# Layer one of a two-layer transformer in one block, with the value projection and half of the output projection among the heads

**Trace summary.** One profiled execution on the slowest core, in us unless ns is written; L12 is line 12 of the kernel. 1 busy time (PEld: TensorE's weight loads), 2 busy tenths in 40 slices (PEclk: granted clock), 3 DMA queues, 4 the chain that ended last, 5 costly groups with the idle time before them and its releaser, 6 DMA issues. The chain is left out here.

```text
span 807.9 us, 9792 instructions; the slowest of 8 cores (791.4 to 807.9 us)
## 1 busy us (share of the span) xinstructions
PE 702.4 (87%) x3662; PEld 576.8 (71%) x3662; DVE 559.5 (69%) x752; ACT 453.1 (56%) x542; POOL 363.3 (45%) x251
## 2 busy tenths in 40 slices
PE   0569779999999999999999967789959888889985
PEld 0348567788888888888888856778958755558974
DVE  2877666599999999989898646766614366454556
ACT  2464456689999999899999224132301144452321
POOL 3375016778877777876666407400000054440110
PEclk9859979999999999999999989899977877777899
DMA  8993133276676777767777203535597085015301
GB/s 222 327 277 109 53 98 110 91 195 190 190 195 198 193 185 203 192 176 199 211 200 197 106 0 102 175 129 194 187 227 154 21 203 148 34 51 195 99 32 53
DMA packets 41170, 123.63 MB, mean 153 GB/s; under 512 B 5249, under 2 KB 10657, under 8 KB 39586
## 3 DMA queue, kind: packets, MB, share of 16 engines
q1 hardware_dynamic: 40482, 120.87, 52.9%
q10 hardware_dynamic: 640, 2.13, 1.0%
HBM read 115.61 MB, written 7.34 MB: 152 GB/s over the span
## 5 line engine op out<-in xcount | busy, mean ns | idle before, releaser
L704 PE MATMUL ffn_ps<-xT,nf_w 128*128 128x512 f32 x1032 | 237.4, 392 | 7.0 <-PEq L337 4.7
L704 PEld LDWEIGHTS ffn_ps<-xT,nf_w 128*128 128x128 f32 x1032 | 195.4, 190 | 48.9 <-issue 8.1
L293 POOL TENSOR_TENSOR nf_w<-stage,nf_w 128x1024 fp32r<-128x1024 f32 x65 | 156.5, 2407 | 5.2
L291 POOL CAST nf_w<-stage 128x1024 fp32r<-128x1024 f32 x65 | 67.6, 1040 | 123.0 <-PE ffn_ps L704 55.1
L721 PE MATMUL ffn_ps<-ffn_inter,nf_w 128*128 128x512 f32 x528 | 120.1, 389 | 0.0
L263 ACT ACTIVATE ffn_ramps<-nf_code 128x1024 f32<-128x1024 int32 x118 | 115.5, 1012 | 0.0
L721 PEld LDWEIGHTS ffn_ps<-ffn_inter,nf_w 128*128 128x128 f32 x528 | 99.1, 188 | 20.5
L1167 POOL TENSOR_SCALAR_AFFINE_SELECT at_prob<-at_prob 128x512 f32<-128x512 f32 x32 | 20.2, 637 | 167.5 <-ACT at_prob L1108 167.0
L272 DVE SCALAR_TENSOR_TENSOR ffn_ramps<-nf_below,ffn_ramps 128x1024 f32<-128x1024 f32 x59 | 72.3, 1225 | 24.6 <-ACT ffn_ramps L263 24.5
L1024 PE MATMUL qkv_ps<-xT,wide 128*128 128x256 f32 (+1 forms) x384 | 73.1, 356 | 13.8 <-DVE wide L945 13.8
L1024 PEld LDWEIGHTS qkv_ps<-xT,wide 128*128 128x128 f32 x384 | 64.2, 208 | 22.5 <-issue 8.9
(11 more groups left out here) (162 smaller groups left out, 882.3 us busy)
## 6 DMA issues: line engine op xcount, KB each, us to landing
nf_code<-in_codes SPq DMA_DIRECT2D x65, 512.0 KB, 5.1
nf_scale<-in_scales SPq DMA_DIRECT2D x130, 256.0 KB, 4.2
stage<-in_qkv_w SPq DMA_DIRECT2D x10, 1024.0 KB, 8.1
k<-between_k SPq DMA_DIRECT2D x24, 256.0 KB, 9.8
l_m_raw<-in_attn_mask SPq DMA_DIRECT2D x8, 512.0 KB, 12.5
l_w_raw<-in_attn_w SPq DMA_DIRECT2D x8, 512.0 KB, 9.2
between_k<-o_rows SPq DMA_DIRECT2D x16, 256.0 KB
stage<-in_o_w SPq DMA_DIRECT2D x8, 512.0 KB, 7.4
```

The costliest lines, as they stand in the source:

```text
L291: self.nc.gpsimd.tensor_copy(slot[:, HI, :], self.value(u)).then_inc(self.w_hi, 1)
L293: self.nc.gpsimd.tensor_tensor(slot[:, LO, :], self.value(u), slot[:, HI, :].bitcast(F32), ALU.subtract).then_inc(self.w_lo, 1)
L704: mm = nc.tensor.matmul(ps[:, m, :], w[:, u % weights.W_SLOTS, wa, kt * P:(kt + 1) * P], xT[:, wb, kt, :], start=(kt == 0 and (wa, wb) == ...
```

**Old kernel.**

| what | value |
|---|---|
| time, median of 3 runs | 808.09 us (807.23 to 814.21) |
| profiled execution, its own time | 809.65 us |
| span of the slowest core | 807.9 us |
| TensorE matmul busy (PE) | 702.4 us, 87% |
| VectorE (DVE), ScalarE (ACT), GpSimd (POOL) busy | 69%, 56%, 45% |
| head loads, keys: 24 transfers, 256.0 KB each | 9.8 us median from issue to landing |
| head loads, queries: 24 transfers, 128.0 KB each | 9.3 us |
| a value weight unit, 1024.0 KB | 8.1 us |

**Task.**

```python
x = layernorm(x + L0_attn(x))          # untouched
x = layernorm(x + L0_ffn(x))           # untouched
q, k, v = x @ wq, x @ wk, x @ wv       # (4, 512, 1024), 32 heads of 32
q, k = rotary(q), rotary(k)
probs = softmax(causal(q @ k.T / sqrt(32)))
x = layernorm(x + (probs @ v) @ wo)
result = x @ W.T + b
w = softmax(sum((x @ Wq.T) * (x @ Wk.T)) / sqrt(32))   # over 8 experts
x = layernorm(x + result + combine(w, x @ A.T, B))     # rank 16 for each expert
```

**Patch.** The three blocks become one function, `layer_one`. Only unit 8 of the values is projected ahead of the heads; head i of the first 24 gets 12 projection matmuls (half of a 128x256 product). Second scores of the later two key tiles are computed for the second query tile alone and share one PSUM bank with value products. Head loads are issued ahead of the value units 10 and 11. The output weights are split at heads 24 to 31 by ScalarE and VectorE, and 48 of the 96 output-projection matmuls run before the last outputs. The expert weights take over the memory of the keys once the heads are done.

```diff
 sync:
+                for n in range(HEAD_SLOTS):
+                    load_heads(sp, n, q_out, k_out, q_sb, k_sb, maxima.loaded[n])
+                for u in range(QK_UNITS + 2, UNITS):
+                    load_unit(u)
+                for p in range(2):
+                    load_piece(p)
...
 scalar:
+                def exponentials(i):
+                    act.wait_ge(k_ready, i + 1)
+                    if i >= PROBS:
+                        act.wait_ge(group_out, (i - PROBS) // FOUR + 1)
+                    e = prob[:, i % PROBS]
+                    a.activation(e[:, 2], psum[:, 4, 0:OWN].rearrange("p (k t) -> p k t", k=2), ACT.Exp).then_inc(late_ready, 1)
+                    a.activation(e[:, 0:2], psum[:, 2 + i % 2, :].rearrange("p (k n t) -> p n k t", k=2, n=2),
+                                 ACT.Exp).then_inc(exp_ready, 1)
+                for m in range(TILES):
+                    take_v(m)
+                maxima.place(act, 0)
+                split_hi(QK_UNITS + 2)
+                for i in range(HEADS):
+                    if i % 2 and i < V_HEADS:
+                        take_v(TILES + i // 2)
+                    exponentials(i)
...
+                    if i == GROUP:
+                        split_hi(UNITS - 1)
+                    if i >= V_HEADS:
+                        piece_part(i - V_HEADS)
+                head_part(HEADS // FOUR - 2)
+                head_part(HEADS // FOUR - 1)
+                for p in range(QHK, LIN):
+                    piece_part(p)
...
 vector:
+                for f in range(HEADS // FOUR - 2, HEADS // FOUR):
+                    head_outputs(f)
+                    head_rest(f)
+                for p in range(QHK, LIN):
+                    piece_rest(p)
+                add_o(0)
+                tile_lo(0)
+                add_o(1)
...
 tensor:
+                def project_v(m, kts):
+                    g, t = divmod(m, TILES)
+                    u = QK_UNITS + g
+                    if kts[0] == 0:
+                        if t == 0:
+                            pe.wait_ge(unit_lo, 2 * u + 2)
+                        if m >= 2:
+                            pe.wait_ge(v_taken, m if m > TILES else m - 1)
+                    for kt in kts:
+                        for wa, wb in PASSES:
+                            mm = nc.tensor.matmul(ps_v(m), xT[:, wa, kt, t * P:(t + 1) * P],
...
+                def v_chunk(i):
+                    if i < V_HEADS:
+                        project_v(TILES + i // 2, range(i % 2 * KT // 2, (i % 2 + 1) * KT // 2))
...
-                    for t in range(TILES):
-                        m = nc.tensor.matmul(ps_k[:, i % 2, t, :], k_i[:, t * P:(t + 1) * P], q_i, start=True, stop=True)
+                    for t in range(2):
+                        nc.tensor.matmul(psum[:, 2 + i % 2, t * OWN:(t + 1) * OWN], k_i[:, t * P:(t + 1) * P], q_i,
+                                         start=True, stop=True)
+                    if i:
+                        pe.wait_ge(late_ready, i)
+                    else:
+                        pe.wait_ge(v_taken, TILES)
+                    for t in range(2, TILES):
+                        m = nc.tensor.matmul(psum[:, 4, (t - 2) * P:(t - 1) * P], k_i[:, t * P:(t + 1) * P], q_i[:, P:OWN],
+                                             start=True, stop=True)
...
+                every = range(KT)
+                project_v(0, every)
+                project_v(1, every)
+                for i in range(HEADS_PER_LOAD):
+                    maxima.scores(pe, i)
+                project_v(2, every)
+                for i in range(HEADS_PER_LOAD, GROUP):
+                    maxima.scores(pe, i)
+                project_v(3, every)
+                maxima.turn(pe, 0)
+                v_chunk(0)
+                for i in range(GROUP, AHEAD):
+                    maxima.scores(pe, i)
+                for i in range(HEADS):
+                    second_scores(i)
+                    if i + AHEAD < HEADS:
+                        maxima.scores(pe, i + AHEAD)
+                    if i:
+                        v_chunk(i)
+                    if (i + AHEAD) % GROUP == GROUP - 1 and i + AHEAD < HEADS:
+                        maxima.turn(pe, (i + AHEAD) // GROUP)
+                    if i > FOUR:
+                        outputs((i - 1) // FOUR - 1, (i - 1) % FOUR)
+                    if i > V_HEADS and i - V_HEADS - 1 < 5:
+                        project_o(0, (0, 1), i - V_HEADS - 1)
...
+                outputs(HEADS // FOUR - 2, TILES - 1)
+                project_o(0, (0, 1), 5)
+                for t in range(TILES):
+                    outputs(HEADS // FOUR - 1, t)
+                for kt in range(6):
+                    project_o(1, (0,), kt)
+                project_o(0, (0, 1), 6)
+                project_o(0, (0, 1), 7).then_inc(o_ready, 1)
+                for kt in range(4, KT):
+                    project_o(1, (1,), kt)
+                project_o(1, (0,), 6)
+                project_o(1, (0,), 7).then_inc(o_ready, 1)
+                turn(0)
                 experts(0)
```

More of the change, by code:

```diff
@@ L860, in project_qkv @@
         table_loaded, row_loaded, rows_filled = sem("table_loaded"), sem("row_loaded"), sem("rows_filled")
[L861 to L864, removed]
+        unit_loaded = [sem(f"unit_loaded{s}") for s in range(2)]
+        unit_hi, unit_lo = sem("unit_hi"), sem("unit_lo")
@@ L865, in project_qkv @@
+        qk_ready, rotated, out_hi, out_lo = (sem(n) for n in ("qk_ready", "rotated", "out_hi", "out_lo"))
         stored = [sem(f"stored{s}") for s in range(2)]
+        v_done, v_taken = sem("v_done"), sem("v_taken")
+        ones_filled, kept, late_ready = sem("ones_filled"), sem("kept"), sem("late_ready")
+        k_ready, exp_ready, group_out, inv_ready, head_ready, head_hi, head_lo = (
+            sem(n) for n in ("k_ready", "exp_ready", "group_out", "inv_ready", "head_ready", "head_hi", "head_lo"))
@@ new lines, in layer_one @@
+        piece_loaded = [sem(f"piece_loaded{s}") for s in range(STAGES)]
+        bias_loaded, piece_hi, piece_lo = sem("bias_loaded"), sem("piece_hi"), sem("piece_lo")
+        o_ready, o_added = sem("o_ready"), sem("o_added")
+        x_turned, x_hi, x_lo = sem("x_turned"), sem("x_hi"), sem("x_lo")
+        r_ready, scores_ready, chain, weights_ready, weighed = (
+            sem(n) for n in ("r_ready", "scores_ready", "chain", "weights_ready", "weighed"))
+        h_turned, h_hi, h_lo, y_ready, half_sum, sum_ready, out_stored = (
+            sem(n) for n in ("h_turned", "h_hi", "h_lo", "y_ready", "half_sum", "sum_ready", "out_stored"))
@@ L866, in project_qkv @@
+        ln_o = LayerNorm(nc, ctx, "l1_ln", o_added, OWN_N)
+        ln = LayerNorm(nc, ctx, "lora_ln", sum_ready, OWN_N, ln_o)
+        r = [x[:, t, :] for t in OWN_TILES]
         tokens = lambda u: OWN if u < QK_GROUPS else SEQ
-        raw_half = lambda u, half: w_raw[:, u % 2, half * KT * P:(half + 1) * KT * P]
+        unit_half = lambda u, half: raw_unit[:, u % 2, half * KT * P:(half + 1) * KT * P]
         w_half = lambda u, comp, half: w[:, u % 2, comp, half * KT // 2:(half + 1) * KT // 2].rearrange("p k a i -> p (k a i)")
-        V_STEPS = QK_GROUPS * TILES
@@ L878, in project_qkv @@
+        pieces += [(ap["lora_b"], b[:, HI, :], b[:, LO, :])]
+        pieces += [(ap["lin_w"][kt], lin(HI, kt), lin(LO, kt)) for kt in range(KT // 2, KT)]
+        width = lambda p: N_QHK if QHK <= p < LIN else D
         with nc.Block() as block:
@@ L894, in _ @@
                             sp.dma_start(dst[comp, u % QK_GROUPS, :, ab],
-                                         o[:, u % 2, comp, ab, 0:tokens(u)].bitcast(F32)).then_inc(stored[u % 2], 16)
-                for u in range(QK_UNITS + 2, UNITS):
-                    load(u)
+                                         rows[:, u % 2, comp, ab, 0:tokens(u)].bitcast(F32)).then_inc(stored[u % 2], 16)
                 for s in range(2):
@@ L918, in outputs @@
                         n = tokens(u)
[L919 to L924, removed]
+                        a.copy(rows[:, u % 2, HI, ab, 0:n], rot[:, 2 * ab, 0:n]).then_inc(out_hi, 1)
@@ new lines, in head_part, with piece_part @@
+                def head_part(f):
+                    act.wait_ge(head_ready, f + 1)
+                    a.copy(oT[:, HI, f, :], o[:, f % 2, :]).then_inc(head_hi, 1)
+                def piece_part(p):
+                    act.wait_ge(piece_loaded[p % STAGES], 16 * (p // STAGES + 1))
+                    if p == 0:
+                        act.wait_ge(v_done, QK_GROUPS * TILES)
+                    if p == QHK:
+                        act.wait_ge(k_ready, HEADS)
+                    if p == LIN:
+                        act.wait_ge(o_ready, OWN_N)
+                    a.copy(pieces[p][1], raw[:, p % STAGES, 0:width(p)]).then_inc(piece_hi, 1)
@@ new lines, in tile_hi, with expert_weights, h_part @@
+                def tile_hi(n):
+                    act.wait_ge(x_turned, n + 1)
```

(195 more changed lines are left out.)

499 lines of the change are left out of this document (136 added, 363 removed).

**Effect.** New time over old: 1.0103, so slower.

| | before | changed |
|---|---|---|
| time, median of 20 runs each | 805.76 us | 813.07 us |
| ratio to before, 95% interval | | 1.0103 (1.0078 to 1.0128) |
| span of the slowest core in the profile | 807.9 us | 812.0 us |
| TensorE matmul busy | 702.4 us, 87% | 686.9 us, 85% |

The kernel became slower by 1%. One thing has to be known to read the numbers: the trace of before fell on an execution in which cores 0 to 3 were granted a lower TensorE clock (median 0.912, against 0.946 on cores 4 to 7), and on the two chips of the experiments, which granted about 0.87, four cores lagged behind the others in most executions, so traces are compared core by core, mostly on core 6, and the times of the experiments are medians of all executions, set beside kernels that ran on the same chip.

A forecast was written before the change was run, and what follows sets the result against it. Layer one was taken as bound by TensorE, with the change moving idle time: start 573 us, heads near 620, outputs' end 727, experts 751, then a 55 us tail, giving 806 us; range 794 to 817.

The forecast's parts named there:

- Units ahead of the heads: Before the heads: two value products fill the wait instead of eight; heads start near 620 us, 24 us earlier.
- the late load of unit 10: Ahead of the first exponential: ScalarE splits unit 10, which loads behind five groups of heads, at about 618 us.
- The heads: Stretch of the heads: 103 us of work with value products and half the output projection, plus 4 for shared-bank waits.
- Behind the heads: Last outputs to experts: 13 us for expert weights' low parts on VectorE, then 10.5 for norm, turn and split.
- The tail: From the experts' start to the kernel's end: claimed to stay at 55 us.
- 727 instead of 721: End of the heads' outputs, in us: forecast for the changed kernel against the kernel before.
- 751 instead of 753.1: Start of the expert products, in us: forecast for the changed kernel against the kernel before.
- the gain of the clock: In the heads: the granted TensorE clock of 0.76 should rise with denser work; no size in us given.
- an even balance: Whole of layer one: most of the heads' gain is given back ahead of and behind them; within 1% had 0.46.
- the start at 573 us: End of units 0 to 7, ahead of layer one's heads: claimed at 573 us in either order.
- The rival for a slower kernel: Around the heads: unit 10 and shared-bank waits cost several us more each, clock falls in both gaps: 818; over 1% slower 0.22.

**Why the prediction was wrong.**

**Main cause of the measured outcome.** The kernel became slower, 813.07 us against 805.76, because the change moved TensorE's work into the heads and left TensorE standing on both sides of them. Ahead of the heads only two of sixteen value products were left to fill the wait for the first head loads: 16.0 us of standing instead of 9.7. Behind the output projection TensorE waits 8.1 us for the norm and 2.4 for the split of the normalized rows, since VectorE first forms the low parts of eight expert weights that the 26 us projection used to cover. Against that the waits at the turns (6.9 to 1.1 us) and the block's start (3.5 us) went; the net is 11.1 us more of standing on a core compared in both traces. Undone on another chip: putting the first addition between the fourth and fifth expert weight took the changed kernel from 855.28 to 849.6 us, and the wait for the norm from 7.8 to 2.6; running four more value products in the wait as well took it to 845.05, level with the kernel before (844.24) within an interval of 0.6% either way.

**Units ahead of the heads.** The prediction put the first heads at 20 us after the first value product and the second scores at 47; they came at 22.0 and 48.8. It was right that the earlier head loads would not come early enough for two products. It counted eight products ahead of the first heads in the kernel before; the trace has seven (168 matmuls), which changes nothing in its sum. It named the late load of unit 10, a weight of the values, as what holds the start; ScalarE did wait 3.8 us for that unit, but TensorE's own last wait there was for the placed maxima, 2.6 us.

**The heads.** 103 us of work and 4 of waits were forecast, 107.8 were measured, with 102.7 busy. The waits at the turns shrank to 1.1 us, where the forecast had them gone.

**Behind the heads.** 13 us for the expert weights, then 10.5 for norm, turn and split, 24 in all from the last outputs to the experts: measured 12.6 to the addition and 23.5 in all. The tail was forecast at 55 us and took 52.2.

**The step that failed** is the other side of the balance: what the kernel before takes from the first value product on. The forecast of 806 us is 233 us from the first value product to the end, and the changed kernel took 232.3. But "727 instead of 721" and "751 instead of 753.1" set it against the slowest core of the trace of before, which had been granted a clock of 0.76 in the heads, and the prediction read this low clock as a loss that denser work would win back. The same trace spoke against that: in a dense value product ahead of the heads that core was granted 0.81 and took 3.37 us, where core 6 was granted 1.00 and took 3.04, so the missing clock was not for want of dense work. On core 6 the old heads were granted 0.95 and took 69.2 us instead of 77.1, outputs ended 138.3 us after the first value product instead of 148.2, and the whole stretch to the end took 220.3 us instead of 234.9. Against that core the same sum would have shown a loss of 12 to 13 us, and against the mean of all eight cores (226.3) one of 6 to 7; the median time grew by 7.3. So what the prediction called the gain of the clock was already there on other cores, and an even balance was in truth a loss; "slower by over 1%" had been given 0.22.

The figure of 806 us itself has a second term at fault, the start at 573 us. On the core from which the prediction reasoned, the stretch from there to the end did shrink by 2 us, from 234.9 to 232.8, as forecast; but in the trace of the changed kernel that core began it at 579.3 us and ended last, at 812.0. The eight cores began it at 570.0 to 579.3 us and took 230.9 to 234.9 us for it, so the core that began last ended last.

**The rival for a slower kernel** named the wait for unit 10, the PSUM bank that scores and value products share, and the clock in the new gaps, 818 us. The shared bank was no part of it: the waits for the exponentials came to 1.3 us in all. The clock was: granted 0.69 and 0.68 in the two stages ahead of the heads and 0.67 in the wait behind them. In the two value products right behind the wait for the heads it was 0.55 and 0.53, and they took 4.96 and 5.15 us there, on core 6, instead of 3.04.

The Trainium skill, page "TensorE: Matmul & The Clock Gate", part 1, says that the array is held at 1.2 GHz unless it has been busy, with 2.4 GHz as the other level. The trace agrees: a value product right behind the 16 us wait and the thinly spread first scores took 4.96 us, one in dense work 3.04.

**What to carry to other kernels.**

Before work is moved to where an engine has room, ask what that work was hiding where it stood: here value products hid part of the wait for the head loads, and the output projection hid eight subtractions on VectorE, so both waits came into the open. When a large in-order block is merged, look at the instruction that the next stage needs first and put it ahead of those that are needed later; a change of order in a few lines was worth 5.7 us. And before a sum is set against one core of a trace, compare the same stage on all of them: the slowest core was granted 0.76 in the heads and took 77 us for them, where another was granted 0.95 and took 69. Which core is the slowest also depends on when each begins the stage, and that spread over 9 us here.

**What the runs showed of the hardware.**

VectorE's steps of one column with two tensor inputs (scalar_tensor_tensor, tensor_tensor) took 1.46 us instead of 0.16 while GpSimd ran subtractions of 128x640, each ending 0.02 us after a GpSimd instruction ended; steps with one tensor input (0.15 us) were not held up. The Trainium skill, page "SBUF — State Buffer", section "Who interferes with whom", says that an instruction of VectorE with two SBUF inputs contends with one of GpSimd that reads SBUF, and calls the port pair that they share an exclusive lock. The trace agrees, down to instructions of one column. For a chain of short dependent steps this is dear: four of them cost 4.5 us more.

On the two chips of the experiments the same kernel before took 844 and 852 us instead of 806, with a mean granted clock by die of 0.85 to 0.90 in most executions, instead of 0.91 and 0.95 in the trace on the first chip. Much of that lies in layer zero, which the change leaves alone: from 200 to 400 us TensorE was busy throughout, granted 1.00 on all cores in the trace of before on the first chip, and 0.81 to 0.87 on the others, in the traces of the changed kernel run again and of the one with four more value products ahead of the heads. The ratio of the changed kernel to the kernel before, measured again on one of them, stayed the same within its interval (1.0125 against 1.0103).
